# Part of the context products of an attention kernel in three bf16 passes, with new orders at its start, in its last head pair and at its end

### Which function is being tuned?

```python
x = x + attn(layernorm(x)); x = x + ffn(layernorm(x))
# attn, 16 heads of 64:
qkv = (iQ @ Wa.T + ba).reshape(b, s, 3, H, AD)
scores = einsum('bhqd,bhkd->bhqk', q, k)
scores = scores + einsum('bhqd,qkd->bhqk', q, rel_emb[clip(k - q, -16, 16) + 16])
t = relu(scores / sqrt(AD) + sn_bias); t = t * t
ctx = einsum('bhqk,bhkd->bhqd', t / (t.sum(-1) + EPS), v)
out = ctx @ Wo.T + bo
# ffn: weight cut to -1, 0, 1 and one scale
out = einsum('bsi,oi->bso', x, w_ternary * scale)
```

### What was edited?

Seven pairs of heads of the eight take the chunks 8, 10, 12 and 14 of each half in three bf16 products: V's halves come out of the V projection's eviction (four VectorE instructions for such a tile in place of one), the squared scores' high half is read in place as the upper 16 bits of each f32, with a stride of two elements, and their low half is made by one more VectorE instruction a group. The last pair goes by single steps. The prepared weights for the end are loaded in 24 pieces over 24 steps, not in 3 pieces at its second. The start interleaves the first two tiles and has 20 matmuls that compute nothing needed. The second layernorm of tile 0 is put ahead of the normalization of the last context; the last tile's layernorm and transposes are put ahead of the ffn before, its ffn goes to another bank in two halves, and the outputs are stored from the SP queue. The diff, cut to its core:

```diff
+def halved_chunk(c):
+    return c in (8, 10, 12, 14)
+def halved(s):
+    return halved_chunk(s % 16) and s < NSTEP - 32
+def n_halved(s):
+    return sum(halved(i) for i in range(s))
...
+    TL = sbuf("tl", 2048, BF16)
...
+    VBB = VB[:, 0:4096].bitcast(BF16)
+    TLF = TL[:, 0:2048].bitcast(F32)
+    THI = TB[:, 0:1024 * NTB].bitcast(BF16).rearrange("p (n k) -> p n k", k=2)
...
-            if p == NPAIR - 1 and ls == 1:
-                e.wait_ge(p_f, u_k(p, 3) + 1)
-                e.wait_ge(g_w[0], 16 * 8)
-                for part in range(3):
-                    e.dma_start(out=X[:, part * 8192:part * 8192 + 8192],
-                                in_=wp_d[:, part * 8192:part * 8192 + 8192]
-                                ).then_inc(c_wp, 16)
+            if p == NPAIR - 1 and 1 <= ls <= 24:
+                if ls == 1:
+                    e.wait_ge(p_f, u_k(p, 3) + 1)
+                    e.wait_ge(g_w[0], 16 * 8)
+                o = (ls - 1) * 1024
+                e.dma_start(out=X[:, o:o + 1024], in_=wp_d[:, o:o + 1024]).then_inc(c_wp, 16)
...
+        def load_again(t):
+            e.dma_start(out=WS[:, t % 2 * 1024:t % 2 * 1024 + 1024],
+                        in_=x_d[t * NP:(t + 1) * NP, :]).then_inc(c_xr[t % 2], 16)
+        def store_out(t, c0, c1):
+            o = OSO + t % 2 * 1024
+            e.dma_start(out=out_d[t * NP:(t + 1) * NP, c0:c1], in_=VB[:, o + c0:o + c1]
+                        ).then_inc(g_o[t % 2], 16)
         for b in range(2):
             e.wait_ge(p_sc[b], NSTEP - 32)
         e.wait_ge(g_c[0], 32 * 8)
         load_ctx(0)
+        e.wait_ge(p_av, NG - 64)
+        e.dma_start(out=VB[:, BOO:BOO + 1024],
+                    in_=bass.AP(bo_d.tensor, 0, [[0, NP], [1, D]])).then_inc(c_bo, 16)
+        load_again(0)
+        load_again(1)
         for b in range(2):
             e.wait_ge(p_sc[b], NSTEP)
         load_ctx(1)
-        e.wait_ge(p_av, NG)
-        e.dma_start(out=VB[:, BOO:BOO + 1024],
-                    in_=bass.AP(bo_d.tensor, 0, [[0, NP], [1, D]])).then_inc(c_bo, 16)
-        e.wait_ge(v_add, NG)
-        for t in range(NT):
-            if t >= 2:
+        for t in range(2, NT + 3):
+            if t < NT:
                 e.wait_ge(v_x1, t - 1)
-            e.dma_start(out=TB[:, t % 2 * 1024:t % 2 * 1024 + 1024],
-                        in_=x_d[t * NP:(t + 1) * NP, :]).then_inc(c_xr[t % 2], 16)
+                load_again(t)
+            if t >= 4:
+                e.wait_ge(v_o, t - 3)
+                store_out(t - 4, 0, D)
             if t in (4, 8):
                 e.wait_ge(p_wo, t)
                 e.wait_ge(g_c[1], 32 * 8)
                 load_ctx(t // 4 + 1)
+        e.wait_ge(v_o, 16)
+        store_out(15, 0, 512)
+        e.wait_ge(v_o, 17)
+        store_out(15, 512, D)
+        e.wait_ge(g_o[0], 16 * 8)
+        e.wait_ge(g_o[1], 16 * 9)
...
+            if halved(g // 2):
+                e.wait_ge(v_tl, 2 * n_halved(g // 2) + b + 1)
+                for k, low in enumerate((0, 0, 1)):
+                    for hh in range(2):
+                        vo = p % 2 * 4096 + c * 256 + (128 if k == 1 else 0) + hh * 64
+                        to = g % NTB * 1024 + hh * 512
+                        mm = e.matmul(AV[hh * 64:hh * 64 + 64, b * 512:b * 512 + 512],
+                                      VBB[:, vo:vo + 64],
+                                      TL[:, b * 1024 + hh * 512:b * 1024 + hh * 512 + 512]
+                                      if low else THI[:, to:to + 512, 1],
+                                      start=False, stop=False, tile_position=(0, hh * 64),
+                                      skip_group_check=True)
+                mm.then_inc(p_av, 1)
+                return
...
+        for k in range(20):
+            e.matmul(FP[:, 0:256], IDB[:, 0:128], IDB[:, 0:256], start=True, stop=True)
         transposes(0, v_lo, a_tc, v_tc, p_t, AVB, 0)
-        transposes(1, v_lo, a_tc, v_tc, p_t, AVB1, 0)
         e.wait_ge(a_tc, 1)
         e.wait_ge(v_tc, 1)
-        for dc in range(NDC):
+        for dc in range(2):
             e.wait_ge(v_wv, dc + 1)
             v_part(0, dc)
-            if dc == 0:
-                e.wait_ge(a_tc, 2)
-                e.wait_ge(v_tc, 2)
+        transposes(1, v_lo, a_tc, v_tc, p_t, AVB1, 0)
+        e.wait_ge(a_tc, 2)
+        e.wait_ge(v_tc, 2)
+        for dc in range(2):
             v_part(1, dc)
-            if dc == 6:
+        for dc in range(2, NDC):
+            e.wait_ge(v_wv, dc + 1)
+            v_part(0, dc)
+            v_part(1, dc)
+            if dc == 5:
...
-        for s in range(1, NSTEP, 2):
+        for s in range(1, NSTEP - 32, 2):
...
+        for s in range(NSTEP - 31, NSTEP):
+            scores(s, 0)
+            scores(s, 1)
+            differences(s)
+            context(2 * s - 2)
+            context(2 * s - 1)
+            if s % 16 == 0:
+                row_sum(s // 16 - 1, 0)
+                row_sum(s // 16 - 1, 1)
...
+            elif t < NT - 1:
+                e.wait_ge(v_o, t)
             else:
-                e.wait_ge(v_o, t)
...
+                e.wait_ge(v_x1, NT)
+            bank = SC[1] if t == NT - 1 else FP
+            for part in ((0,), (1,)) if t == NT - 1 else ((0, 1),):
+                for dc in range(NDC):
+                    for k in range(2):
+                        xs = t % 2 * 2048 + k * 1024 + dc * 128
+                        for n in part:
+                            ws = WFT + dc * 1024 + n * 512
+                            mm = e.matmul(bank[:, n * 512:n * 512 + 512], QB[:, xs:xs + 128],
+                                          X[:, ws:ws + 512], start=(dc == 0 and k == 0),
+                                          stop=(dc == NDC - 1 and k == 1))
+                mm.then_inc(p_ff, 1)
...
-        context(NG - 4)
-        context(NG - 3)
...
+            if t < NT - 1:
+                transposes(t, v_lo2, a_tc2, v_tc2, p_t2, AVB, t)
             if t + 2 < NT:
                 wo_tile(t + 2)
+            if t == NT - 2:
+                e.wait_ge(v_x1, NT - 1)
+                transposes(NT - 1, v_lo2, a_tc2, v_tc2, p_t2, AVB2, 0)
             ffn_tile(t)
...
+            bias = TB[:, BVO:BVO + 1024]
+            if not halved_chunk(t):
+                e.tensor_tensor(vst(t)[:, 0:1024], SC[t % 2][:, 0:1024], bias,
+                                ALU.add).then_inc(v_v, 1)
+                return
+            n = 2 * sum(halved_chunk(i) for i in range(t))
+            halves = vst(t)[:, 0:896].bitcast(BF16).rearrange("p (a k b) -> p a k b", a=7, k=2)
+            full = TLF[:, 0:896].rearrange("p (a b) -> p a b", a=7)
+            e.tensor_tensor(TLF[:, 0:1024], SC[t % 2][:, 0:1024], bias,
+                            ALU.add).then_inc(v_vh, 1)
+            e.wait_ge(v_vh, n + 1)
+            e.tensor_copy(out=vst(t)[:, 896:1024], in_=TLF[:, 896:1024])
+            e.tensor_copy(out=halves[:, :, 0, :], in_=full).then_inc(v_vh, 1)
+            e.wait_ge(v_vh, n + 2)
+            e.tensor_tensor(halves[:, :, 1, :], full, halves[:, :, 0, :],
+                            ALU.subtract).then_inc(v_v, 1)
...
+        e.wait_ge(c_x[0], 16)
+        statistics(x_in(0), 0, v_l0[0], 0)
         e.wait_ge(c_id, 16)
         e.tensor_copy(out=IDB[:], in_=IDS[:, 0:256]).then_inc(v_set, 1)
-        for t in range(2):
-            e.wait_ge(c_x[t], 16)
-            statistics(x_in(t), t, v_l0[t], 0)
-        for t in range(2):
-            normalize(x_in(t), x_normed(t), t, v_l0[t], a_sd, 0)
+        normalize(x_in(0), x_normed(0), 0, v_l0[0], a_sd, 0)
+        e.wait_ge(c_x[1], 16)
+        statistics(x_in(1), 1, v_l0[1], 0)
         low_tile(x_normed(0), 0, a_hi, v_lo)
-        low_tile(x_normed(1), 1, a_hi, v_lo)
         low_wv(0)
         copy_low(0)
+        normalize(x_in(1), x_normed(1), 1, v_l0[1], a_sd, 0)
+        low_wv(1)
+        low_tile(x_normed(1), 1, a_hi, v_lo)
+        low_wv(2)
         copy_low(1)
-        low_wv(1)
-        low_wv(2)
+        e.wait_ge(c_x[2], 16)
+        statistics(x_in(2), 2, v_ln, 0)
         low_wv(3)
-        first_norm(2)
-        for dc in range(4, NDC):
+        e.wait_ge(v_lo, 1)
+        e.wait_ge(p_t, 1)
+        normalize(x_in(2), x_normed(2), 2, v_ln, a_sd, 0)
+        low_wv(4)
+        low_tile(x_normed(2), 2, a_hi, v_lo)
+        for dc in range(5, NDC):
             low_wv(dc)
+        first_norm(3)
...
+                if t == NT - 1:
+                    split_wq(1)
...
+        def low_half(g):
+            b = g % 2
+            to = g % NTB * 1024
+            n = n_halved(g // 2)
+            e.wait_ge(a_t, g + 1)
+            if n >= 1:
+                last = max(i for i in range(g // 2) if halved(i))
+                e.wait_ge(p_av, 2 * last + b + 1)
+            e.tensor_tensor(TL[:, b * 1024:b * 1024 + 1024], TB[:, to:to + 1024],
+                            THI[:, to:to + 1024, 1], ALU.subtract).then_inc(v_tl, 1)
...
-        for s in range(NSTEP + 7):
```

(162 more changed lines are left out.)

### What does the profiler show before the change?

How to read it: one execution, slowest core, us unless ns; L and a number is a source line. 1 busy time by engine, 2 the same in 40 slices (tenths; PEclk the granted TensorE clock), 3 DMA queues, 4 the chain that set the end, 5 groups by cost and what they waited for, 6 DMA issues and landing times.

```text
span 1814.2 us, 32728 instructions; the slowest of 8 cores (1807.0 to 1814.2 us)
## 1 busy us (share of the span) xinstructions
PE 1712.1 (94%) x11148; PEld 719.0 (40%) x11314; DVE 1228.8 (68%) x1361; ACT 1140.3 (63%) x1192; POOL 135.9 (7%) x154
## 2 busy tenths in 40 slices
PE   5999989999999999999999999999997887999997
PEld 2444433334333433433443343343332233444443
DVE  5676745687786877868778686876856775444443
ACT  3122128888888888888888888888887971111111
POOL 1011101100100110010011001001000000000000
PEclk9999999999999999999999999999999998999998
DMA  6366544213211411321231241122115042322110
GB/s 204 113 201 210 184 142 107 73 31 74 93 45 27 126 48 38 83 78 48 54 96 48 42 106 61 43 61 95 42 28 173 1 120 71 104 74 88 61 56 38
DMA packets 180530, 153.61 MB, mean 85 GB/s; under 512 B 114512, under 2 KB 155600, under 8 KB 179984
## 3 DMA queue, kind: packets, MB, share of 16 engines
q1 hardware_dynamic: 161856, 85.67, 18.7%
q0 software_dynamic: 17792, 65.15, 9.4%
q10 hardware_dynamic: 720, 0.69, 0.1%
HBM read 86.28 MB, written 65.14 MB: 83 GB/s over the span
## 4 chain that ended last, share of the span: by engine, by line
PE 81%; DVE 6%; issue 4%; DMA 3%; SPq 3%; ACT 1%; POOL 0%; DVEq 0%; ACTq 0%; POOLq 0%
PE av L613 23%; PE sc L562 18%; PE fp L513 17%; PE sc L722 9%; PE fp L740 6%; PE sc L490 4%; PE fp L535 2%; SPq L388 1%; PE av L482 1%; PE sc L588 1%; DMA wprep<-bl 1%; DVE ac L998 1%; SPq L396 1%; DMA cl<-banddram 1%; ACT tb L1183 1%
## 5 line engine op out<-in xcount | busy, mean ns | idle before, releaser
L998 DVE TENSOR_TENSOR ac<-ac,tb 128x1024 f32<-128x1024 f32 x480 | 573.8, 1244 | 186.1 <-ACT tb L1192 185.1
L1183 ACT ACTIVATE tb<-sc,cst 128x1024 f32<-128x1024 f32 x502 | 532.9, 1112 | 210.7 <-PE sc L562 143.7
L1192 ACT ACTIVATE tb<-tb 128x1024 f32<-128x1024 f32 x512 | 512.9, 1054 | 6.1
L613 PE MATMUL av<-tb,vb 128*64 128x512 f32 x2048 | 470.1, 601 | 1.1 <-DMA vb<-vdram 1.1
L562 PE MATMUL sc<-qb,kb 64*128 64x512 bf16 (+8 forms) x3792 | 380.7, 337 | 19.8 <-ACT tb L1183 19.2
L513 PE MATMUL fp<-xnt,wh 128*128 128x512 bf16 x1421 | 328.7, 381 | 15.8 <-issue 7.8
L562 PEld LDWEIGHTS sc<-qb,kb 64*128 64x128 bf16 x3792 | 154.2, 94 | 277.2 <-issue 166.7
L613 PEld LDWEIGHTS av<-tb,vb 128*64 128x64 f32 x2048 | 136.2, 137 | 248.0 <-issue 245.7
L513 PEld LDWEIGHTS fp<-xnt,wh 128*128 128x128 bf16 x1536 | 141.8, 98 | 181.1 <-issue 27.2
L722 PE MATMUL sc<-xnt,kb 128*128 128x512 bf16 x752 | 167.5, 380 | 1.2 <-issue 0.5
L490 PE MATMUL sc<-kb,xnt 128*128 128x512 bf16 x496 | 134.8, 383 | 5.4 <-DVE vb L816 2.9
(11 more groups left out here) (102 smaller groups left out, 1021.5 us busy)
## 6 DMA issues: line engine op xcount, KB each, us to landing
banddram<-pt POOLq DMA_DIRECT2D x32, 1024.0 KB, 4.7
bl<-banddram SPq DMA_DIRECT2D x576, 32.0 KB, 2.2
tb<-x SPq DMA_DIRECT2D x32, 512.0 KB, 3.8
cl<-banddram SPq DMA_DIRECT2D x576, 2.0 KB, 1.8
ws<-wat SPq DMA_DIRECT2D x16, 512.0 KB, 6.7
ws<-wft SPq DMA_DIRECT2D x16, 512.0 KB, 6.0
vb<-vdram SPq DMA_DIRECT2D x8, 1024.0 KB, 6.2
out<-vb POOLq DMA_DIRECT2D x16, 512.0 KB, 2.9
```

What stands on the lines that cost most here:

```text
L613: mm = e.matmul(AV[hh * 64:hh * 64 + 64, b * 512:b * 512 + 512], VB[:, vo:vo + 64], TB[:, to:to + 512], start=(c == 0), stop=(c == 15), ti ...
L998: e.tensor_tensor(acc, acc, tt, ALU.add).then_inc(v_add, 1)
L1183: e.activation(out=TB[:, to:to + 1024], in_=SC[b][:, 0:1024], func=AF.Relu, bias=cc(SNB), scale=1.0).then_inc(a_re[b], 1)
L1192: e.activation(out=TB[:, to:to + 1024], in_=TB[:, to:to + 1024], func=AF.Square).then_inc(a_t, 1)
```

### What were the times without the change?

| | us |
|---|---|
| median of 3 runs | 1817.49 (1815.81 to 1817.72) |
| the profiled execution, its own time | 1815.77 |
| its span on the slowest core | 1814.2 (cores: 1807.0 to 1814.2) |
| TensorE matmul busy | 1712.1 (94%) |
| VectorE busy | 1228.8 (68%) |
| ScalarE busy | 1140.3 (63%) |
| chain that ended last | PE 81%, DVE 6%, issue 4%, DMA 3%, SPq 3% |
| granted TensorE clock, mean of the core | 0.987 |

### What was expected?

The prediction took TensorE to bound the seven pairs before the last, and neither TensorE nor ScalarE to be full in the last pair. Terms of -16, -13, -10, -6 and -3 us sum to -48, about 1769 us, range 1752 to 1788.

### What happened to the run time?

Change in run time: -2.6%.

The changed kernel takes 1768.16 us (median of 4 runs, 1767.25 to 1771.07) against 1816.69 us before on the same chip: ratio 0.9735, 95% interval 0.9719 to 0.9752, 48.5 us less. The forecast was 1769 us. The profiled execution has a span of 1769.5 us on core 2, which was the slowest core before too (1814.2 us): 44.7 us less in the two traces that are compared here.

What follows compares the result with a forecast made beforehand.

Steps and rivals of the forecast that it cites:

- Context products: Seven pairs before the last: three bf16 products cost 0.70 to 0.74 us a group, not 0.9; about -20, net -16 us.
- late low halves: Seven pairs: VectorE's 112 more instructions leave it little room, so 4 us of the context products' saving is taken back.
- The rival of the forecast: VectorE falls behind, each of 56 halved steps holds TensorE 1.2 us: +69 us, about 1835 us; slower given 0.03.
- Last pair: Last pair: weight load in pieces ends the 7.58 us band wait, single steps feed ScalarE earlier; 13 of 20.6 us idle back.
- The turn to the end: At the turn: the 9.7 us wait for the second layernorm vanishes, as VectorE starts it during the next output projection; -10 us.
- The last ffn: Last ffn: the 2.1 us wait, the slow 8.75 us of matmuls and the transposes before it shorten; -6 us.
- The start: Kernel start: 16.4 us pass before the first transpose; the earlier tile 0 gives -3 us.

### Why was the prediction right, and where a step of it was wrong?

The forecast was 48 us less, 1769 us, made of five terms; 1768.2 us came out, from 1816.7, and 44.7 us less between the two traced executions, to which the sizes below belong. That it was met within 1 us is in part luck. The steady part, the last pair and the turn had the right mechanism and nearly the right size. The term for the start did not come, because a cost and a queue were left out; larger gains in the last pair and at the end made up for it.

**Context products, forecast -16 us: the net right, both of its parts too small.** It was said that TensorE bounds the seven pairs, that three bf16 products cost 0.70 to 0.74 us a group and not 0.9, about 20 us in all, and that 4 us would be given back to late low halves. A group costs 0.68 us with a strided operand. A half (16 steps of a pair, which end with their row sums on TensorE) fell from 77.45 to 76.27 us, 15.3 us over 13 halves; with all products in f32 the halves were back at 77.4 us or more. The Trainium skill, "FP8 and Floating Point Precision", section "TensorE Precision Notes", has true f32 as four passes of high and low parts. An estimate from that page is that three passes take three quarters of the time; the trace agrees, with 0.68 to 0.90. The Trainium skill, "SBUF — State Buffer", section "Door 1: The DMA port swizzle (why `[64,N]` ≈ `[32,N]`)", lets bf16 reads stride up to 8 elements free of penalty; the trace nearly agrees for a stride of two, 0.225 to 0.235 us a pair against 0.22 dense.

**Given back, forecast 4 us "for late low halves": about 7 came, and the cause is only half that.** The 112 groups save 0.22 us each, 24 us; 1.2 us a half over 14 halves are 16.5 us. TensorE's row sums waited 8.5 us for VectorE in all and not 3.0. With the low halves cut to 32 columns 3.5 us came back, in every second half, and the kernel took 1764.4 us. The rest stays with next to no low halves: in the trace the last adds of the other halves stand behind the splits of K on VectorE, and the row sums wait for them. The rival of the forecast, in which each of 56 steps holds TensorE for one low half, did not happen; its price, 56 times 1.2 us, is 67 us and not the 69 that was stated.

**Last pair, forecast -13 us: mechanism right, size too small, -16.5.** It was said that single steps and the load of the weights in pieces give ScalarE its idle time back. Both count. With double steps alone put back the kernel took 1774.4 us and the first half of that pair 66.2 us in place of 61.0; with the three large loads alone, 1778.0 us and 74.7. The forecast counted idle time, but not the slower matmuls behind the 7.6 us wait for the band, the position terms of the scores that are loaded in small pieces: the window had a granted clock of 0.97 in this stretch before and 1.00 after, and the 16 records behind that wait took 5.31 us before against 3.65. A new wait of 4.9 us for the low halves of the context, at the first output projection, took a part back.

**The turn to the end, forecast -10 us: right, -9.6.** Two additions to the row sums, two reciprocals of 3.3 us each and three further instructions of VectorE stood ahead of the second layernorm. Put ahead again alone they brought back a wait of 9.7 us, and the kernel took 1778.4 us.

**The last ffn, forecast -6 us: -8.8, with a part that was not in the sum.** The forecast named a wait of 2.1 us, the matmuls of 8.75 us and the transposes ahead. From the transposes of tile 14 to the last instruction it was 32.8 us before and 24.7 after, 8.1 less. Of these 1.7 us are the last tile's matmuls (7.07 us and not 8.75) and 1.5 us the stretch from those transposes to the last ffn. The largest part, 4.9 us, lies behind the last matmul: 8.2 us to the end before and 3.3 after, where VectorE finishes only half a tile (0.75 us and not 1.28) and SP and not GpSimd stores it. The forecast put nothing for it. All this is read from the traces; no run put these parts back, so how the 4.9 us divide between the half tile and the other queue stays open.

**The start, forecast -3 us: this step failed.** "The earlier tile 0 gives -3" looked at the start of the work and not at what ends the stage. The first transposes did come 2.6 us earlier (13.8 against 16.4 us), but the first row sum of the attention came 5.5 us later on the slowest core. Over the cores the shift is -1.6 to +5.9 us, so the means of the eight cores show better what happened (us):

| | before | changed | changed, all context products in f32 | changed, V loaded earlier |
|---|---|---|---|---|
| TensorE's wait for VectorE's copies of transposes, V projection | 1.5 | 7.0 | 2.5 | 5.7 |
| first scores start | 253.8 | 252.0 | 245.4 | 250.1 |
| first context product starts | 272.0 | 273.7 | 266.3 | 262.6 |
| first row sum starts | 343.0 | 344.7 | 337.9 | 337.0 |

In the four other traced kernels that start like the changed one the first row sum is at 341.1 to 343.1 us, so a gain of 3 us is missing everywhere and a loss is not certain. Two things were left out. First, the sum had no term for making V's halves: 3.6 us of VectorE in place of 1.2 for each of four tiles. TensorE waits for it in the V projection. Without it, with all context products in f32, the first scores come 8.3 us earlier than in the kernel before, and with it only 1.8 (2.1 to 3.5 in the four other traces). So the new order of the start did gain, and V's halves took most of that back; this is also why the kernel with all products in f32 is only 10.6 us longer (1778.8 us) and not 16. Second, the first context product waited 11.3 us for V on the slowest core (7.2 to 11.8 over the cores, at most 4.0 before). The queue of SP issues four band loads, 32 small DMAs in 19 us, ahead of the load of V, and they began at 248.1 us against 247.1, behind the landing of the last store of the prepared weights: what TensorE gained ahead of them became a wait. With the load of V issued behind the first band load the wait was gone and the kernel took about 1759.4 us. That the load also took longer (9.1 us against 6.4), beside a store of the band, is seen in the traces and was not tested; nor did any run leave out the twenty matmuls at the start or put the order of the first two tiles back alone.

So the main cause of the 48.5 us is time that TensorE lost outside the steady loop, in waits, in the slower matmuls behind them and behind its last matmul: about 35 of the 44.7 us between the traces lie in the last pair, the turn and the last two tiles, 15 in the bf16 products, less 5.5 lost at the start. By the runs that put one part back, the last pair's two parts are worth 6.2 and 9.8 us, the turn 10.2 and the bf16 products with all that they cost 10.6.

### What carries over to other kernels?

Price a gain at the instruction that ends the stage, not where the work gets faster: if a load issued in order on a busy queue ends it, earlier work turns into a longer wait (here 11.3 us). Cut a large load that shares a queue with small urgent ones into pieces (9.8 us here), and count with a wait of TensorE also the slower matmuls behind it. Where f32 products bound TensorE, three bf16 products of high and low halves saved a quarter of their time here (0.68 against 0.90 us a group). Charge them with everything that makes the halves, in the stage where it is made, and ask whether the engine that makes them keeps up at the synchronisation points and not only on average: of 24 us saved on TensorE 10.6 us were left in the kernel's time.

### What did the runs show of the hardware?

Every second bf16 element of an f32 tile serves as moving operand of a matmul at nearly full pace (0.225 to 0.235 us a pair of 512 columns, against 0.22 dense). Small DMAs of 32 KB and 2 KB cost SP 0.42 to 0.61 us of issue each, so the eight of a band take about 4.6 us. Behind a wait of 12.4 us the first eight f32 matmuls took 3.68 us where 1.94 is usual, and behind one of 7.6 us sixteen took 5.31 where 3.65 is.
